# Attention in quarter-array matmuls, with softmax denominators from pairwise sums of exponentials

### What does this kernel compute?

```python
h = layernorm(x)
q, k, v = h @ Wq.T, h @ Wk.T, h @ Wv.T        # 16 heads of 64, rotary on q and k
att = softmax(q @ k.T / 8) ; o = (att @ v) @ Wo.T
x = x + layernorm(o)
f = real(ifft(fft(layernorm(x)) @ w_freq)) + bias   # = layernorm(x) @ M + bias
x = x + layernorm(f)
```

### Which lines change?

- Scores, values, background: every half-array matmul becomes two of 64 rows by 64 columns. An item of the table names what the upper rows and the lower rows do (v value, s sum, b background), and each part is issued for columns 0 to 63 and 64 to 127.
- Values: V is kept without columns of ones; both heads' values go to one PSUM tile (128x512).
- Denominators: VectorE adds the exponentials of each two key tiles (128x1024 bf16, 256 additions); TensorE multiplies the sum by a 64x64 block of ones into a second PSUM tile. VectorE copies it out; the copies on GpSimd (and on ScalarE at the end) go.
- The buffers of exponentials rise from 5 to 8, with 4 for sums.
- All eight blocks of the frequency weights are folded in the K pass and the first half of the Q pass, with four load buffers instead of two at a time; the first exponential waits for all folds (the wait was for 12 of 20 counts before).
- The order of units of M, the tables, and the split of the small GpSimd steps are new.

```diff
-NPT = 5
+NPT = 8
+NPS = 4
...
+DVE_FIRST = ("", "amaaamaaaamPaQaamarraaamaxa", "PQaamarraamaxa", "aPQaamrmarxaaam", "aaQPmaaraaamarax", "PaQmaararaamxa", "amaPQmaararaamaax", "aPQmaararmaaxa", "amPaQaaarraaax")
+DVE_STEADY = "aPaQrtaaaTrUaaax"
+POOL_FIRST = ("", "", "", "", "", "MMEMWW", "", "M", "")
+POOL_STEADY = "gh"
...
-            if r >= NT and r % 2 == 1 and r < NT + 8:
-                fold((r - NT) // 2)
+            if r in (3, 5):
+                edge_fold((3, 5).index(r))
+            if r % 2 == 1 and 7 <= r < 23:
+                fold((r - 7) // 2)
...
-            for r in (0, 64):
-                ins = e.matmul(pss_of(i)[:, 8 * r:8 * r + 512],
-                               U1[r:r + 64, T * p + 128 * kt:T * p + 128 * kt + 128],
-                               U0[r:r + 64, T * p + QG * qg:T * p + QG * qg + QG], start=True, stop=True)
+            for c in (0, 64):
+                for r in (0, 64):
+                    o = T * p + 128 * kt + c
+                    ins = e.matmul(pss_of(i)[c:c + 64, 8 * r:8 * r + 512], U1[r:r + 64, o:o + 64],
+                                   U0[r:r + 64, T * p + QG * qg:T * p + QG * qg + QG], start=True, stop=True)
...
-                o = 1536 * kt + 192 * (hp % HP) + 64 * head
-                ins = e.matmul((pvA, pvB)[head], U2[r:r + 64, o:o + 128],
-                               PT_of(NT * hp + kt)[r:r + 64, 512 * head:512 * head + 512],
-                               start=(k == 0), stop=(k == 2 * NT - 1))
+            def part(c, done=None):
+                o = 1024 * kt + 128 * (hp % HP) + c
+                ins = e.matmul(ps_val[c:c + 64, :], U2[r:r + 64, o:o + 64],
+                               PT_of(k)[r:r + 64, 8 * c:8 * c + 512], start=start, stop=stop)
...
+        def sum_part(side):
...
+            def part(c, done=None):
+                ins = e.matmul(ps_sum[c:c + 64, :], sones[r:r + 64, :], two_of(j)[r:r + 64, 8 * c:8 * c + 512],
+                               start=start, stop=stop)
...
+                for c in (0, 64):
+                    for part, _ in parts:
+                        part(c)
...
+        def add_two(j):
+
+            e.wait_ge(a_exp, 2 * j + 2)
+            e.tensor_tensor(two_of(j), PT_of(2 * j), PT_of(2 * j + 1), ALU.add).then_inc(v_add, 1)
...
-            for head in (0, 1):
-                o = 64 * head
-                ins = e.tensor_tensor(OT[qg % 2][o:o + 64, QG * p:QG * p + QG], pvs[head][o:o + 64, :],
-                                      rec[o:o + 64, :], ALU.mult)
-            ins.then_inc(v_ot, 1)
+            e.wait_ge(v_pv, hp + 1)
+            e.tensor_tensor(OT[qg % 2][:, QG * p:QG * p + QG], pvs, rec[:], ALU.mult).then_inc(v_ot, 1)
...
             if i == 0:
-                e.wait_ge(g_fold, 12)
-            if i >= NPT:
-                q = i - NPT
-                e.wait_ge(t_v, 2 * NT * (q // NT) + V_DONE[q % NT])
+                e.wait_ge(g_fold, 20)
```

More of the change, by code:

```diff
@@ L43 @@
-TILE_AT = 8
-TILE_ORDER = (("o", 0), ("o", 1), ("f", 0), ("o", 2), ("f", 1), ("o", 3), ("f", 2), ("f", 3))
[L45 to L74, removed]
@@ L80, in host_constants, with pe_steps @@
+ON_GPSIMD = ()
+def pe_steps(hp):
+    table = PE_FIRST[hp] if hp < len(PE_FIRST) else PE_LAST if hp == HP * NQG - 1 else PE_STEADY
+    return [step.split() for step in table]
 def host_constants():
@@ L181, in build @@
     d_p0t, d_st, d_wedge = S("d_p0t"), S("d_st"), [S("d_wedge0"), S("d_wedge1")]
-    d_wm = [S("d_wm0"), S("d_wm1")]
+    d_wm = [S(f"d_wm{i}") for i in range(4)]
     d_wv = [S("d_wv0"), S("d_wv1")]
-    d_wk, d_wq, d_wo, d_bias = S("d_wk"), S("d_wq"), S("d_wo"), S("d_bias")
+    d_wk, d_wq, d_bias = S("d_wk"), S("d_wq"), S("d_bias")
+    d_wo = [S("d_wo0"), S("d_wo1")]
     d_x = [S(f"d_x{i}") for i in range(NB)]
@@ L248, in build @@
     psG = [psB[:, 1024:1536], psB[:, 1536:2048]]
-    M_PAIRS = [(4 * (u // 2) + u % 2, 4 * (u // 2) + 3 - u % 2) for u in range(8)] + [None, (17, 18)] + [(2 * u - 1, 2 * u) for u in range(10, 18)] + [None, (36, 37)]
+    M_PAIRS = ([(4 * (u // 2) + 3 * (u % 2), 4 * (u // 2) + 1 + u % 2) for u in range(8)] + [None, (17, 18)]
+               + [(19 + 2 * b, 20 + 2 * b) for b in range(4)] + [None, (36, 37)] + [(19 + 2 * b, 20 + 2 * b) for b in range(4, 8)])
+    M_COLS, M_EDGES = (8, 14), (9, 15)
+    M_ROWS_AT = (0, 4, 13, 17)
     NPA, NUNIT = 19, len(M_PAIRS)
@@ L258, in build @@
     psv_of = lambda g: (ps3, ps1, ps2)[g % 3]
[L260 to L262 removed]
+    PT_of = lambda i: slot(PTb, i, NPT)
+    two_of = lambda j: xs[:].bitcast(BF16)[:, 4096 + 1024 * (j % NPS):5120 + 1024 * (j % NPS)]
     pss_of = lambda i: (ps0, ps1)[i % 2]
[L264 removed]
+    ps_val, ps_sum = ps2[:, 0:512], ps2[:, 512:1024]
+    adds_of = lambda eng, j: sum(1 for k in range(j + 1) if (k % 8 in ON_GPSIMD) == (eng == "gpsimd"))
     NSTEP = NQG * HP * NT
@@ L323, in _ @@
         for g in range(NT):
-            if g == NT - 1:
-                e.wait_ge(t_qp, NT)
-                e.dma_start(out=St, in_=st_h[:]).then_inc(d_st, 16)
             to_rT(NT + g, U0, g)
[L330 to L335, removed]
+        e.wait_ge(g_m, 21)
         xload2(0); xload2(1)
@@ L521, in m_edges, with wo_blocks @@
             e.tensor_copy(Msb[0:1, 4608:4609], ccol[0:1, 8:9]).then_inc(g_m, 1)
[L522 to L540, removed]
+            e.wait_ge(g_m, 13)
+        def wo_blocks(k):
+            if k == 0:
+                e.wait_ge(t_m, NUNIT - 1)
+                wload(W1[:, 0:2048], wo_h[0:256], d_wo[0])
+                wload(W1[:, 6144:8192], wo_h[768:1024], d_wo[0])
+            else:
+                e.wait_ge(t_m, NUNIT)
+                wload(W1[:, 2048:6144], wo_h[256:768], d_wo[1])
+        adds = [j for j in range(NSTEP // 2) if j % 8 in ON_GPSIMD]
+        rows, blocks = 0, 0
+        for hp in range(HP * NQG):
+            what, tc = TILE_ORDER[(hp - 1) % HP]
+            n = TCQ * ((hp - 1) // HP - 1) + tc
+            for task in POOL_FIRST[hp] if hp < len(POOL_FIRST) else POOL_STEADY:
+                if task == "a":
+                    add_two(adds.pop(0))
+                elif task == "M":
+                    m_rows(rows)
+                    rows += 1
+                elif task == "E":
+                    m_edges()
+                elif task == "W":
+                    wo_blocks(blocks)
+                    blocks += 1
+                elif task == "g":
+                    ln_scale(ln_of(2 if what == "o" else 4, n))
+                elif what == "o":
                     after_oproj(n)
@@ L619, in m_start @@
                 e.wait_ge(d_p0t, 32)
[L620 to L623, removed]
+                e.wait_ge(d_st, 32)
+                e.wait_ge(g_fold, 20)
         def m_operands(k):
@@ L643, in m_has_last, with m_part, m_size @@
             return stage[3](i) is not None
+        def m_part(u, side, at):
+            (kx, ky) = M_PAIRS[u]
+            if side == "up":
+                nx = 4 + m_has_last(kx)
+                bank, k, j = (0, kx, at) if at < nx else (1, ky, at - nx)
+                turn, start = at == nx, at == 0
+                r, turned = 0, t_xturn if at == nx - 1 else None
+            else:
+                bank, k, j = (1, ky, at) if at < 4 else (0, kx, at - 4)
+                turn, start = at == 4, at == 0
+                r, turned = 64, t_yturn if at == 3 else None
+            if turn:
+                e.wait_ge(t_yturn if side == "up" else t_xturn, u + 1 - (u > 8) - (u > 14))
+            stop = at == m_size(u)[side] - 1
+            i, b, m, (stat, mov, last_stat, last_mov, col) = m_operands(k)
+            lhs, rhs = (stat(i, b, m)(j), mov(i, j)) if j < 4 else (last_stat(i, b, m), last_mov(i)[:, 0:512])
+            def part(c, done=None):
+                ins = e.matmul(psG[bank][c:c + 64, :], lhs[r:r + 64, c:c + 64], rhs[r:r + 64], start=start, stop=stop)
+                if c and turned is not None:
+                    ins.then_inc(turned, 1)
+                if c and done is not None:
+                    ins.then_inc(done, 1)
+            return part
+        def m_size(u):
+            kx, ky = M_PAIRS[u]
+            return {"up": 8 + m_has_last(kx) + m_has_last(ky), "dn": 8}
         def m_columns(u):
+            m_start(u)
             ps, stage = psG[0], A if u == 8 else B
@@ L752, in values, with value_part @@
+            ins.then_inc(t_sc, 1)
+        done_v, done_s = {"up": 0, "dn": 0}, {"up": 0, "dn": 0}
+        last_v, last_s, seen = [None], [None], [0]
+        def value_part(side):
+            k, r = done_v[side], 0 if side == "up" else 64
+            hp, kt = k // NT, k % NT
+            issued = done_v["up"] + done_v["dn"]
+            if seen[0] < k + 1:
+                e.wait_ge(a_exp, k + 1)
+                seen[0] = k + 1
+            if issued == 0:
                 e.wait_ge(a_vev, NT)
@@ L764, in values @@
-            ins.then_inc(t_v, 1)
+            if last_v[0] not in (None, side):
+                e.wait_ge(t_v, issued)
```

(165 more changed lines are left out.)

239 lines of the change are left out of this document (77 added, 162 removed), and 33 rows, old and new, of tables (PE_FIRST, PE_LAST, PE_STEADY).

### What did one profiled run look like?

How to read it: one execution, slowest core, us unless ns; L and a number is a source line. 1 busy time by engine, 2 the same in 40 slices (tenths; PEclk the granted TensorE clock), 3 DMA queues, 4 the chain that set the end, 5 groups by cost and what they waited for, 6 DMA issues and landing times.

```text
span 763.3 us, 15603 instructions; the slowest of 8 cores (759.6 to 763.3 us)
## 1 busy us (share of the span) xinstructions
PE 701.6 (92%) x5321; PEld 328.2 (43%) x5321; DVE 451.6 (59%) x560; ACT 540.1 (71%) x576; POOL 295.6 (39%) x390
## 2 busy tenths in 40 slices
PE   1899999999888899888999999999999999999885
PEld 0455444444444444443444444444444444444332
DVE  3255359798554456653576555664665477546584
ACT  2345200000677688889999999999999999999644
POOL 4253046297471005432233423343334344333243
PEclk9999999999999999999999999999999999999998
DMA  8668395767640000026020211022102021022302
GB/s 198 146 153 189 58 149 130 151 136 172 108 166 1 1 2 1 1 62 106 15 70 29 55 36 50 29 43 70 43 28 63 37 43 43 29 70 43 111 1 111
DMA packets 61296, 56.32 MB, mean 74 GB/s; under 512 B 48018, under 2 KB 50450, under 8 KB 60194
## 3 DMA queue, kind: packets, MB, share of 16 engines
q1 hardware_dynamic: 54240, 40.41, 20.8%
q0 software_dynamic: 5680, 8.98, 8.2%
q10 hardware_dynamic: 1300, 5.93, 2.7%
HBM read 44.30 MB, written 8.39 MB: 69 GB/s over the span
## 4 chain that ended last, share of the span: by engine, by line
PE 81%; DVE 5%; ACT 4%; issue 4%; DMA 4%; POOL 2%; DVEq 0%; ACTq 0%; POOLq 0%; SPq 0%
PE psB L761 27%; PE psA L743 15%; PE psB L683 12%; PE psB L817 12%; PE psA L683 10%; PE psB L639 4%; DMA W<-wvt 3%; ACT xs L1184 2%; PE psA L700 1%; DMA hr<-wim 1%; ACT hr L1184 1%; POOL Msb L434 1%; DVE rec L1025 1%; DVE bst L926 1%; DVE bst L923 1%
## 5 line engine op out<-in xcount | busy, mean ns | idle before, releaser
L1184 ACT ACTIVATE xs<-psA 128x1024 bf16<-128x1024 f32 x410 | 395.6, 1035 | 136.3 <-PE psA L743 126.9
L761 PE MATMUL psB<-xs,U 64*128 64x512 bf16 x1640 | 274.3, 378 | 1.5 <-PE psB L761 0.2
L743 PE MATMUL psA<-U 64*128 64x512 bf16 x1024 | 205.2, 379 | 15.0 <-ACT xs L1184 7.0
L761 PEld LDWEIGHTS psB<-xs,U 64*128 64x128 bf16 x1640 | 93.7, 94 | 77.4 <-issue 40.1
L743 PEld LDWEIGHTS psA<-U 64*128 64x128 bf16 x1024 | 63.4, 93 | 129.1 <-issue 111.2
L1025 DVE RECIPROCAL rec<-rec 128x256 f32<-128x256 f32 x62 | 107.1, 1733 | 9.2 <-POOL rec L445 9.1
L1184 ACT ACTIVATE hr<-psA 128x1024 bf16<-128x1024 f32 x102 | 105.5, 1034 | 8.7 <-PE psA L743 7.9
L1019 DVE COPY hr<-psB 128x512 f32<-128x512 f32 x31 | 21.4, 692 | 143.1 <-PE psB L761 143.1
L444 POOL COPY rec<-hr 64x512 f32<-64x512 f32 x31 | 18.8, 606 | 206.2 <-DVE hr L1020 205.9
L683 PE MATMUL psB<-W,U 128*128 128x512 bf16 x432 | 98.1, 384 | 0.0
L761 PE MATMUL psB<-hr,U 64*128 64x512 bf16 x408 | 81.8, 376 | 0.3 <-PE psB L761 0.2
(11 more groups left out here) (164 smaller groups left out, 747.0 us busy)
## 6 DMA issues: line engine op xcount, KB each, us to landing
xs<-x SPq DMA_DIRECT2D x32, 512.0 KB, 5.2
out<-x1g SPq DMA_DIRECT2D x15, 512.0 KB, 2.7
xs<-wrm ACTq DMA_DIRECT2D x3, 1024.0 KB, 6.9
W<-wvt POOLq DMA_DIRECT2D x2, 1024.0 KB, 24.6
W<-wkpt POOLq DMA_DIRECT2D x1, 2048.0 KB, 26.7
W<-wqpt POOLq DMA_DIRECT2D x1, 2048.0 KB, 21.2
xs<-wim ACTq DMA_DIRECT2D x2, 1024.0 KB, 8.5
hr<-wim SPq DMA_DIRECT2D x2, 1024.0 KB, 6.0
```

Source lines behind the costliest of these rows:

```text
L743: ins = e.matmul(pss_of(i)[:, 8 * r:8 * r + 512], U1[r:r + 64, T * p + 128 * kt:T * p + 128 * kt + 128], U0[r:r + 64, T * p + QG * qg:T * ...
L761: ins = e.matmul((pvA, pvB)[head], U2[r:r + 64, o:o + 128], PT_of(NT * hp + kt)[r:r + 64, 512 * head:512 * head + 512], start=(k == 0), st ...
L1184: e.activation(PT_of(i), pss_of(i), AF.Exp, scale=0.125).then_inc(a_exp, 1)
```

### How long did it take before?

| | |
|---|---|
| time, median of 3 runs | 766.5 us (766.11 to 766.58) |
| time of the profiled execution | 764.8 us |
| span of its slowest core | 763.3 us (others 759.6 to 763.0) |
| TensorE matmul busy | 701.6 us, 92% |
| ScalarE busy | 540.1 us, 71% |
| VectorE busy | 451.6 us, 59% |
| GpSimd busy | 295.6 us, 39% |

### What happened to the run time?

Run time went up by 7.6%.

The kernel became slower: 826.0 us (median of 4 runs, 818.2 to 828.4) against 766.3 us, a ratio of 1.076 with a 95% interval of 1.069 to 1.084. In some executions the cores of one die show a lower granted clock and take longer, and the times and ratios here leave those out. The profiled execution took 824.4 us, 822.9 us on its slowest core.

A forecast was written before the change was run, and what follows sets the result against it. The prediction took ScalarE's exponentials (0.92 us) as the floor, with VectorE deciding how much gain is kept. 766.5 - 24 (first stage) - 8 (later steps) + 2 (folding) = 736.5 us, range 717 to 763.

The forecast's parts named there:

- TensorE needs half a pair of matmuls less in each step: All attention steps: 0.11 us a step less on TensorE, to about 0.85 (first stage) and 0.78 us (later).
- VectorE has room in the later steps: Later 384 steps: VectorE's 0.57 us a step plus 0.35 for additions, less 0.05 for halved scaling, against 0.92 per exponential.
- a gain of 8 us: Later 384 steps: ScalarE, already waiting little, sets the pace at 0.93 us a step, saving 384 x 0.022 = 8 us.
- The first stage, freed of its waits for folds too, comes to 1.00 us a step, 24 us less.: First eight head pairs, 128 steps: from 1.19 to 1.00 us a step, 128 x 0.19 = 24 us saved.
- Folding in K's pass costs 2 us.: Before attention: folding all blocks in K's pass loads the weights beside GpSimd's rotary sums, charged at 2 us.
- The strongest way to the other side: Attention steps: additions near 1.3 us beside GpSimd, VectorE needing 1.2 then 1.0 us a step, kernel near 785; slower 0.13.

### Why was the prediction wrong?

The forecast was 736.5 us with 717 to 763 as range; the kernel took 826.0 us.

**The main cause.** The new additions put VectorE's queue between the exponentials and TensorE's queue. TensorE works in order: a sum matmul whose addition is late holds back the next scores (at one turn of a head pair by 1.49 us), and ScalarE runs out of them; VectorE works in order too, and its additions stand behind reciprocals, statistics and copies that partly wait for TensorE. The last 384 of the 512 steps went from 365 to 407 us. With the additions taken out and the sum matmuls fed by the exponentials themselves, every matmul kept, they took 357 us. So the additions and the wait for them cost 50 us there, of which 8 would have been the gain. The waits agree: TensorE stood 44 us for additions in these steps, and not at all with them taken out.

**The second cause.** The frequency weights' 1 MB loads, moved into K's pass, ran beside the transposes of the rotary results. The first exponential of the slowest core came at 227 us, not 198. With the loads cut to 8 columns and the folds left where they were, it came at 200 us at the latest. With all the bytes but the loads and folds later (on its slowest core issued one by one, at 95 to 179 us, where the first four had gone out in two pairs at 89 and 130 us) it came at 210 us at the latest, and then GpSimd's last fold was what it waited for. So the cost depends on when the loads run beside the transposes, and not on their bytes alone.

Step by step:

- *TensorE needs half a pair of matmuls less in each step (a pair is two half-array matmuls side by side), if four quarter-array matmuls take the time of two halves, and ScalarE then sets the pace at 0.93 us a step.* Right. Eight quarters took 0.63 us in the trace after where four halves had taken 0.61, and without the additions the later steps ran at 357 / 384 = 0.93 us.
- *VectorE has room in the later steps, with about 0.57 + 0.35 - 0.05 = 0.87 us a step.* The size was right: 81.43 us busy for 95 exponentials is 0.86 us a step. The step that failed is what was read from it. It treated VectorE as a budget, below 0.92 us and therefore harmless, and gave the later steps a gain of 8 us. They lost 42. VectorE is in a ring of waits with two other engines, and at 0.87 of 0.92 us it did not make up the time in which it waited itself: in 200 us of these steps it stood 15 us for exponentials and 16 for value matmuls.
- *The first stage, freed of its waits for folds too, comes to 1.00 us a step, 24 us less.* It came to 141 / 128 = 1.10 us, 10 us less. Without the additions it took 130 us on the median core, 11 us less than with them, so the additions account for some 11 of the 14 us that are missing. By which wait is open: on the slowest core TensorE stood only 3.3 us for additions in this stage. Waits of TensorE for folds are not in the trace of the kernel before either. Its largest there, from 198 to 350 us, are for VectorE's copies of the background results (L981) and for exponentials (L1184), and none is put down to GpSimd:

```profile
PE psB L639 <- DVE W L981: 6.7, 4, 1.9
PE psA L743 <- ACT xs L1184: 6.3, 14, 1.1
```

- *Folding in K's pass costs 2 us.* This term was mis-sized: it cost 29 us on the slowest core. It looked at GpSimd's sums, which did not matter, and not at what the loads do to the transposes that run at the same time: their longest time to landing went from 15.6 to 27.8 us, and VectorE's waits for them from 9.0 to 45.6 us.
- *The strongest way to the other side: additions nearer 1.3 us than 0.69, 785 us.* They took 0.72 us in the mean, close to their best. The loss came without it.

Three experiments narrow the link down. Shorter work on VectorE helps by about a quarter of what it frees: with each addition done over 64 of its 1024 columns the later steps were 24 us shorter, with each reciprocal done over 32 of its 256 columns 18 us. Spreading the additions between the long operations, with no work less, gave 9 us of 50: TensorE's waits for additions fell from 44 to 17 us, but the new order made VectorE wait 21.6 us for GpSimd and TensorE 15 us for VectorE's residuals. It does not show what an order without such new waits would give, so how much of the loss is the place in the queue stays open. Additions of 64 columns still left 382 us, 26 above the kernel without them (382.5 against 356.5), though VectorE had little more to do: it was busy 240 us of these steps against 213. TensorE stood 25.5 us for those short additions, and on the slowest core its granted clock never fell in these steps. So the 26 us go with the wait and not with the clock. No run kept VectorE's additions and took only TensorE's wait for them away. What the whole kernel would take without both causes was not run either. An estimate from the stages (198 us to start, 130 and 357 us of steps, 48 us at the end) is 733 us for a core's span, near the forecast.

What TensorE's tiling costs: the Trainium skill's TensorEngine Tiling (Array Packing), in "Restrictions", says that column tiling turns off the fast weight load. In this case a weight load of 64x64 took 106 ns in the mean, one of 64x128 before the change 94 ns, for half the columns; this agrees with it. The loads overlap the matmuls, and no run shows them to set the time. The same page, in "The Solution", gives 64x64 tiling as four independent tiles, and the trace agrees with 0.63 us for eight matmuls.

### What carries over to other kernels?

When work moves from a full engine to another one, ask not only whether that one has room but whether a result of it is now waited for in the full engine's in-order queue. If it is, its own waits and whatever stands ahead in its queue count, and a mean load just below the pace of the bottleneck can be too much. Here 0.86 of 0.93 us a step cost 42 us, and with the helper busy only 63% of the time 17 us were still lost. Test it by feeding the consumer from data that is there already, with all the consumer's instructions kept: here that gave back 50 us where shortening the helper's work gave 24.

When a large load is moved earlier, look at what shares the DMA engines at its new time. The median latency of the transposes stayed at 3.3 us; only the longest ones and the waits for them told of it.

### What did the runs show of the hardware?

- A short wait on TensorE can be paid twice, but mostly was not. After 1.49 us of idle time between matmuls, the granted clock was 0.50 for over 2 us (matmuls of 0.63 us instead of 0.38). Yet in the 384 later steps of that core TensorE waited 36 times for an addition, 44 us in all, and the clock was at 0.50 for 10.2 us. With the additions spread it never fell in these steps on any core: those waits were of 0.8 us at most.
- The crowding of the DMA transposes differs from core to core in one execution. With the early loads the first exponential came between 202 and 227 us, and in other kernels with the same loads between 203 and 232 us. Without their bytes all eight cores lay within 197 to 200 us, and with the loads spaced out within 207 to 210 us. A kernel whose slowest core counts pays the worst of eight.
